# Content projections of both token halves side by side in one PSUM bank, in a three-stage transformer kernel

## Chip, cores and metric

The kernel runs on one core of one Trainium2 chip. The metric is the device time of one launch in microseconds (us). Engines: PE is TensorE, DVE is VectorE, ACT is ScalarE, POOL is GpSimd, SP is SyncE, which here only issues transfers.

## The reference

The input x is 8 batches of 1024 tokens by 256 channels. Per batch, with a layer norm ahead of each of the four blocks:

```python
x = x + attention_a(norm(x))   # one shared 16-wide q = k for all heads
x = x + ffn(norm(x))           # FP4-quantised activations and weights, 704 hidden
x = x + attention_b(norm(x))   # the block that the change touches
x = x + ffn(norm(x))

# attention_b: 16 heads, latents of 64 (kv) and 128 (q) channels
k_content = heads(kv_c @ W_kdec, 16);  q_content = heads(q_c @ W_qdec, 16)
k_rope = rope(heads(x @ W_krope, 32)); q_rope = rope(heads(q_c @ W_qrope, 32))
scores = causal(concat(q_content, q_rope) @ concat(k_content, k_rope).T / sqrt(48))
```

## The kernel before

Attention B works on groups of four heads, one group per phase, four phases per batch. A phase runs `attend(g)` for its group and, beside it, a list of side tasks of other work. PE, ACT, DVE and POOL each have a program in fixed order. That order is written by a planner at build time: every task yields a planned time before each step, and `side_by_side` merges the tasks by those times. On the chip each engine then runs its list strictly in that order and waits on semaphores. The planned length of a task (14.5 for `project`) and a stretch factor per phase fix the times. SP has a list of its own. Each phase ends with a barrier of all engines.

In a batch of the loop the side tasks are:

- first phase (g = 0): output product of attention B of the batch before (`out_b`), `project(1)`, all of that batch's second FFN. `attend` also has 48 score chunks for the row maxima here (M, lines L759 on PE and L1327 on DVE).
- second phase: `project(2)`, attention A of the next batch (`att_a`).
- third phase: `project(3)`, the first three tiles of the next batch's first FFN.
- fourth phase: the other five tiles, `latents`, `project(0)` for the next batch.

In each phase `attend` runs 48 exponential chunks (E): two matmuls on PE (L776 with the stacked q and k, L777 with the extra rows QX and KX), an exponential on ACT (L1086), and after every fourth chunk the value product (L741), four matmuls in four column tiles of 32. From the 33rd chunk on, maxima chunks X of the next group run between them. The row maxima come into QX by DVE at L1335 ahead of the first E.

`project(g)` makes q and k of group g. There are two sides (side 0 is q, side 1 is k) and two token halves c of 512 columns. For each half there is a rope product (L1024 and L1026 for side 0, L1032 for side 1, into banks B5 and B6) and a content product (L1037, into the low 64 partitions of bank B7). The order is rope, content, rope, content per side. A rope product goes on through DVE (two multiplies, L1483 and L1485), POOL (sum, L654), ACT (high half-precision part, L1204) and POOL (low part, L658). A content product goes through ACT (high part CHI, L1209) and DVE (low part CLO, L1492, which reads B7 and CHI). B7 is one buffer, so from the second on each content product waits for the low part before it, and a rope product waits for the DVE multiplies of the one before. Then `stack` on SP spills the parts to DRAM (L522, L525) and reads them back stacked (L528, L531).

The content parts that E needs beside the stack are copied on chip by `extras`, the first thing that SP does in a phase:

```python
sp.dma_start(QX[32:96, :], CLQ[:, :]).then_inc(extras_in, 16)
for s in range(G):
    sp.dma_start(KX[32 + 16 * s:48 + 16 * s, s, :],
                 CHK[16 * s:16 * s + 16, :]).then_inc(extras_in, 16)
```

The first E of a phase waits for all of them on PE, and ACT waits for them ahead of each content copy.

## Time and profile before

| | us |
|---|---|
| median of 3 timed runs | 4657.64 (4655.62 to 4665.99) |
| span of the profiled execution, first to last instruction | 4658.7 |
| PE busy | 3565.0 (77%) |
| DVE busy | 2906.1 (62%) |
| ACT busy | 1547.8 (33%) |
| POOL busy | 1382.0 (30%) |

For the profiled execution only the span is listed, no time around it. The span is 1.1 us above the median of the timed runs. A time within the program is counted from the start of the span. A busy share is a mean over stages with different limits, so each stage has to be read for itself. One batch of the loop takes about 557 us; the batch from 1352 to 1911 us is the one whose rows are shown.

### The profile page before, as it was taken

The numbers are of one execution on the slowest core, as the hardware profiler recorded it, in microseconds if no ns is written. First come the engines' busy times: TensorE is split into PE (matmuls) and PEld (weight loads), VectorE is DVE, ScalarE is ACT, GpSimd is POOL, SyncE is SP. The second block draws the span as 40 slices with busy tenths as digits, with TensorE's granted clock in tenths as the row PEclk, the third lists the DMA queues.
The fourth block names the chain that finished last, engine by engine and source line by source line (L and its number), as shares of the span: only waits on it lengthen the run. The fifth ranks groups of instructions, "written<-read, shape, count | busy, mean of one in ns | idle before, by whom it ended". The sixth has DMA issues, their size and how long they took to land.

```text
span 4658.7 us, 57579 instructions
## 1 busy us (share of the span) xinstructions
PE 3565.0 (77%) x20618; PEld 1884.0 (40%) x20618; DVE 2906.1 (62%) x7506; ACT 1547.8 (33%) x3130; POOL 1382.0 (30%) x1580
## 2 busy tenths in 40 slices
PE   3668877788777887788776887778877788778876
PEld 2333434344434444344343443434444344434323
DVE  5635584865838566585656757486583865749437
ACT  1213333333323333233332333333333333323341
POOL 1321132332414223241323413233141422324214
PEclk8779988899888998899988998889998899989887
DMA  1012101121020210202102111112101121020200
GB/s 57 1 34 74 29 19 35 32 62 34 3 58 10 62 35 3 67 1 62 35 3 67 40 31 28 35 32 62 35 3 35 32 62 34 3 66 1 71 19 10
DMA packets 96911, 160.62 MB, mean 34 GB/s; under 512 B 13905, under 2 KB 33233, under 8 KB 95569
## 3 DMA queue, kind: packets, MB, share of 16 engines
q1 hardware_dynamic: 96592, 156.60, 13.0%
q8 instruction: 172, 2.82, 0.2%
q14 instruction: 147, 1.20, 0.1%
HBM read 81.05 MB, written 58.72 MB: 30 GB/s over the span
## 4 chain that ended last, share of the span: by engine, by line
PE 33%; DVE 27%; issue 17%; POOL 12%; ACT 5%; DMA 4%; SPq 1%; POOLq 0%; DVEq 0%; another core or an unknown queue 0%; ACTq 0%
DVE NM L1327 5%; POOL HQ L683 5%; PE PS L1032 5%; POOL SC L678 3%; PE PS L926 3%; DMA BIG<-content_parts_d 3%; PE PS L807 2%; PE PS L741 2%; PE PS L776 2%; DVE SC L1273 2%; DVE ST L1239 2%; PE PS L777 2%; PE PS L1037 2%; PE PS L759 2%; PE PS L1011 2%
## 5 line engine op out<-in xcount | busy, mean ns | idle before, releaser
L1086 ACT ACTIVATE BIG<-PS 128x512 f32<-128x512 f32 (+3 forms) x1536 | 701.2, 489 | 928.2 <-PE PS L777 925.3
L1327 DVE TENSOR_REDUCE NM<-PS 128x1 f32<-128x512 f32 (+3 forms) x1536 | 803.8, 549 | 126.1 <-PE PS L762 108.0
L759 PE MATMUL PS<-BIG 128*128 128x512 f16 (+3 forms) x1536 | 498.0, 355 | 302.9 <-DVE NM L1327 210.9
L776 PE MATMUL PS<-BIG 128*128 128x512 f16 (+3 forms) x1536 | 514.7, 342 | 132.0 <-ACT BIG L1086 50.3
L926 PE MATMUL PS<-WGU_hi,SC 128*128 128x352 f16 x2048 | 500.2, 339 | 79.8 <-DVE SC L1447 67.4
L678 POOL TENSOR_TENSOR SC<-SC 128x352 f16<-128x352 f32 x256 | 238.9, 933 | 926.2 <-DVE SC L1282 926.2
L777 PE MATMUL PS<-QX,KX 128*128 128x512 f16 (+3 forms) x1536 | 508.6, 338 | 0.0
L630 POOL TENSOR_SCALAR_AFFINE_SELECT BIG<-BIG 128x512 f32<-128x512 f32 x256 | 165.0, 645 | 894.0 <-ACT BIG L1086 892.9
L654 POOL TENSOR_TENSOR SC<-SC 128x512 f32<-128x512 f32 x128 | 162.1, 1266 | 815.1 <-DVE SC L1485 815.1
L683 POOL TENSOR_TENSOR HQ<-SC,BMH 128x352 f16<-128x352 f16 x512 | 391.4, 786 | 20.1
L759 PEld LDWEIGHTS PS<-BIG 128*128 128x128 f16 x1536 | 152.7, 101 | 583.7 <-DVE NM L1327 411.0
L741 PE MATMUL PS<-BIG,VB 128*32 128x512 f32 (+3 forms) x3072 | 353.6, 534 | 18.9 <-POOL BIG L630 17.4
L776 PEld LDWEIGHTS PS<-BIG 128*128 128x128 f16 x1536 | 152.4, 100 | 483.1 <-ACT BIG L1086 200.3
L926 PEld LDWEIGHTS PS<-WGU_hi,SC 128*128 128x128 f16 x2048 | 201.2, 104 | 251.0 <-issue 71.3
L1163 ACT ACTIVATE SC<-PS 128x352 f32<-128x352 f32 x256 | 118.9, 464 | 537.7 <-PE PS L926 537.7
L971 PE MATMUL PS<-WD_hi,SC 128*128 128x256 f16 x1536 | 254.6, 287 | 44.9 <-ACT SC L1169 44.8
L1169 ACT ACTIVATE SC<-PS 128x768 f16<-128x768 f16 x256 | 207.4, 810 | 202.2 <-PE PS L959 196.6
L926 PE MATMUL PS<-WGU_lo,SC 128*128 128x352 f16 x1024 | 260.6, 339 | 0.0
L762 PE MATMUL PS<-TRI,IDB 128*128 128x128 bf16 x1024 | 237.1, 234 | 0.0
L1483 DVE TENSOR_TENSOR SC<-PS,COS 128x512 f32<-128x512 f32 x128 | 88.2, 689 | 200.2 <-PE PS L1026 141.2
L1444 DVE SCALAR_TENSOR_TENSOR SC<-SC,PS 128x352 f32<-128x352 f32 x256 | 132.6, 518 | 115.7 <-ACT SC L1163 104.0
L959 PE MATMUL PS<-IDH,HQ 128*128 128x128 f16 x1536 | 136.8, 229 | 76.1 <-POOL HQ L683 42.9
(188 smaller groups left out, 6214.6 us busy)
## 6 DMA issues: line engine op xcount, KB each, us to landing
BIG<-rope_parts_d SPq DMA_DIRECT2D x192, 256.0 KB, 3.8
rope_parts_d<-SC SPq DMA_DIRECT2D x128, 256.0 KB, 2.4
BIG<-content_parts_d SPq DMA_DIRECT2D x128, 128.0 KB, 5.4
XU<-n_L_attn_a_hidden_states SPq DMA_DIRECT2D x8, 1024.0 KB, 5.6
content_parts_d<-SC SPq DMA_DIRECT2D x64, 128.0 KB, 2.5
XV<-XU SPq DMA_DIRECT2D x8, 1024.0 KB, 4.8
out_y<-XV SPq DMA_DIRECT2D x8, 1024.0 KB, 4.5
content_parts_d<-CLQ SPq DMA_DIRECT2D x32, 128.0 KB, 2.6
```

The source lines that it names most:

```text
L678: po.tensor_tensor(HV, H1, H2, ALU.subtract).then_inc(h_rounded, 1)
L683: po.tensor_tensor(blocks(HQ[:, i % 2, j, 0:HH]), blocks(HV), spread(BMH[:, i % 2, 3 + j, :], HH // BLK), ALU.mult).then_inc(hq_parts, 1)
L741: last = mm(PS[32 * s:32 * s + 32, 3 + c, q0 - 512 * c:512], VB[:, g % 2, kt, s, :], PT[:, n % 2, s, 0:q1 - q0], start=(kt == 0), stop=(kt ...
L759: last = mm(o[:, 0:w], q[:, s, qt * P:(qt + 1) * P], kk[:, s, k0:k1], start=True, stop=not diagonal)
L762: last = mm(o[:, w - P:w], IDB[:, :], TRI[:, :], start=False, stop=True)
L776: mm(o[:, 0:q1 - q0], kk[:, s, kt * P:(kt + 1) * P], q[:, s, q0:q1], start=True, stop=False)
L777: mm(o[:, 0:q1 - q0], KX[:, s, kt * P:(kt + 1) * P], QX[:, q0:q1], start=False, stop=True).then_inc(e_psum, 1)
L926: last = mm(o[:, 0:HH], XQP[:, xh, at:at + P], WGU[wh][:, k, n0:n0 + HH], start=(n_mm == 0), stop=(n_mm == 5))
L971: last = mm(B7[:, 0:C], HQT[:, half, hh * 384 + j * P:hh * 384 + (j + 1) * P], WD[wh][:, 3 * half + j, :], start=(n_mm == 0), stop=(n_mm = ...
L1032: last = mm(o, w[:, k, g, :], XTB[:, k, cols], start=(k == 0), stop=(k == KC - 1))
L1086: ac.activation(PT[:, n % 2, s, 0:q1 - q0], ring(u, kind)[:, 0:q1 - q0], ACT.Exp, scale=SCALE_B).then_inc(e_done, 1)
L1327: ve.tensor_reduce(out, o[:, 0:k1 - k0], AX.X, ALU.max, negate=True).then_inc(m_done, 1)
```

## The change

Both halves of a content product go into one bank, half 0 into partitions 0 to 63 and half 1 into partitions 64 to 127, by two matmuls in two column tiles of 64. The high and the low part are then made once per side on 128 partitions instead of twice on 64. The order per side becomes rope, rope, content. CLQ and CHK hold both halves in the same way, so the copies of `extras` are cut by half (10 instead of 5), and so are the content reads of `stack` (14 stacked transfers instead of 10). The planned length of `project` goes from 14.5 to 13.5, which shifts the planned times of all that follows it in a phase.

```diff
-STACK_DMAS = 10
+STACK_DMAS, EXTRA_DMAS = 14, 10
+PJ_SIDE, PJ_ROPE, PJ_CONTENT = 5.2, 1.9, 3.5
-        CLQ = sb("CLQ", [RKV, T], F16)
-        CHK = sb("CHK", [RKV, T], F16)
+        CLQ = sb("CLQ", [P, 512], F16)
+        CHK = sb("CHK", [P, 512], F16)
-            return ("project", (g, beside), 14.5)
+            return ("project", (g, beside), 13.5)
 # extras, SP
-                sp.dma_start(QX[32:96, :], CLQ[:, :]).then_inc(extras_in, 16)
-                for s in range(G):
-                    sp.dma_start(KX[32 + 16 * s:48 + 16 * s, s, :],
-                                 CHK[16 * s:16 * s + 16, :]).then_inc(extras_in, 16)
+                for c in range(2):
+                    cols = slice(512 * c, 512 * c + 512)
+                    sp.dma_start(QX[32:96, cols], CLQ[64 * c:64 * c + 64, :]).then_inc(extras_in, 16)
+                    for s in range(G):
+                        at = 64 * c + 16 * s
+                        sp.dma_start(KX[32 + 16 * s:48 + 16 * s, s, cols], CHK[at:at + 16, :]).then_inc(extras_in, 16)
 # stack, SP
-                    sp.wait_ge(lo_ready, 2 * (side + 1))
+                    sp.wait_ge(lo_ready, side + 1)
-                        sp.dma_start(dst[96 + 16 * j:112 + 16 * j, :, :], content_parts_d[side, part, :, :]
-                                     .rearrange("(s p) t -> p s t", p=16)).then_inc(stacked, 16)
+                        for c in range(2):
+                            sp.dma_start(dst[96 + 16 * j:112 + 16 * j, :, 512 * c:512 * c + 512],
+                                         content_parts_d[side, part, c, :, :]
+                                         .rearrange("(s p) t -> p s t", p=16)).then_inc(stacked, 16)
 # project, PE
-                    else:
-                        if u >= 3:
-                            pe.wait_ge(lo_ready, u // 2)
-                        w, latent = (WQD, QC) if side == 0 else (WKD, KVT)
-                        last = mm(B7[0:64, :], w[:, 64 * g:64 * g + 64], latent[:, cols], start=True, stop=True)
+                    yield t0 + (1 + PJ_SIDE * side + PJ_CONTENT) * kf
+                    if side == 1:
+                        pe.wait_ge(lo_ready, 1)
+                    w, latent = (WQD, QC) if side == 0 else (WKD, KVT)
+                    for c in range(2):
+                        last = mm(B7[64 * c:64 * c + 64, :], w[:, 64 * g:64 * g + 64], latent[:, 512 * c:512 * c + 512],
+                                  start=True, stop=True, tile_position=(0, 64 * c))
 # project, ACT and DVE, once per side
-                        ac.activation(CHI[side][0:64, cols], B7[0:64, :], ACT.Copy).then_inc(hi_ready, 1)
+                        ac.activation(CHI[side], B7, ACT.Copy).then_inc(chi_ready, 1)
-                        ve.tensor_tensor(CLO[side][0:64, cols], B7[0:64, :], CHI[side][0:64, cols],
-                                         ALU.subtract).then_inc(lo_ready, 1)
+                        ve.tensor_tensor(CLO[side], B7, CHI[side], ALU.subtract).then_inc(lo_ready, 1)
```

The first place is PE in the loop's second phase, from the fifth E chunk on. Names: WKR and WKX are the rope weights of side 1, WQD and WKD the content weights, 64x512 is a content product, 32x512 the value product. Before:

```order
L1037 MATMUL PS<-QC,WQD 64x512
L776 MATMUL PS<-BIG 128x512
L777 MATMUL PS<-QX,KX 128x512
L1032 MATMUL PS<-XTB,WKR 128x512 x2
L776 MATMUL PS<-BIG 128x512
L777 MATMUL PS<-QX,KX 128x512
L1032 MATMUL PS<-XTB,WKX 128x512 x2
L776 MATMUL PS<-BIG 128x512
L777 MATMUL PS<-QX,KX 128x512
L741 MATMUL PS<-BIG,VB 32x512 x4
L1037 MATMUL PS<-KVT,WKD 64x512
L776 MATMUL PS<-BIG 128x384
```

The same place in the changed kernel, whose L785 and L786 are the E pair, L1041 side 1's rope and L1048 the content pair:

```order
L1041 MATMUL PS<-XTB,WKR 128x512 x2
L785 MATMUL PS<-BIG 128x512
L786 MATMUL PS<-QX,KX 128x512
L1041 MATMUL PS<-XTB,WKX 128x512 x2
L785 MATMUL PS<-BIG 128x512
L786 MATMUL PS<-QX,KX 128x512
L750 MATMUL PS<-BIG,VB 32x512 x4
L785 MATMUL PS<-BIG 128x384
L786 MATMUL PS<-QX,KX 128x384
L1041 MATMUL PS<-XTB,WKR 128x512 x2
L1041 MATMUL PS<-XTB,WKX 128x512 x2
```

The content product between the two rope products of side 1 is gone from there (it stands two E chunks behind the second one now). In the whole phase, eleven E chunks stood ahead of the last rope product (WKX of half 1) and three content products; now nine chunks and one content pair do.

The second place is DVE in the loop's first phase, from the first rope product of `project(1)`; NM is the row maxima, COS and SIN the rope multiplies, CLQ the content low part. Before:

```order
L1483 TENSOR_TENSOR SC<-PS,COS 128x512
L1485 TENSOR_TENSOR SC<-PS,SIN 128x512
L1327 TENSOR_REDUCE NM<-PS 128x1 x3
L1492 TENSOR_TENSOR CLQ<-PS,SC 64x512
L1483 TENSOR_TENSOR SC<-PS,COS 128x512
L1327 TENSOR_REDUCE NM<-PS 128x1
L1485 TENSOR_TENSOR SC<-PS,SIN 128x512
```

Now, with L1343 the maxima, L1499 and L1501 the multiplies and L1507 the low part:

```order
L1499 TENSOR_TENSOR SC<-PS,COS 128x512
L1501 TENSOR_TENSOR SC<-PS,SIN 128x512
L1343 TENSOR_REDUCE NM<-PS 128x1 x2
L1499 TENSOR_TENSOR SC<-PS,COS 128x512
L1343 TENSOR_REDUCE NM<-PS 128x1
L1501 TENSOR_TENSOR SC<-PS,SIN 128x512
L1343 TENSOR_REDUCE NM<-PS 128x1 x2
L1507 TENSOR_TENSOR CLQ<-PS,SC 128x512
```

The low part no longer stands between the two rope halves.

The third place is SP at the start of the loop's second phase. Before:

```order
L510 DMA QX<-CLQ 64x1024
L512 DMA KX<-CHK 16x1024 x4
L504 ISA
L504 DMA out_y<-XV 128x8x256
L542 DMA XV<-XU 128x2048
```

Now:

```order
L515 DMA QX<-CLQ 64x512
L518 DMA KX<-CHK 16x512 x4
L515 DMA QX<-CLQ 64x512
L518 DMA KX<-CHK 16x512 x4
L507 ISA
L507 DMA out_y<-XV 128x8x256
```

Five more transfers stand ahead of everything else of the phase.

## Rows read from the trace of the kernel before

**Rows 1.** Page: the chain that ended last, by engine.

```profile
PE 33%; DVE 27%; issue 17%; POOL 12%; ACT 5%; DMA 4%; SPq 1%; POOLq 0%; DVEq 0%; another core or an unknown queue 0%; ACTq 0%
```

**Rows 2.** Stretches: length, busy of PE, PEld, DVE, ACT, POOL, clock, DMA share, GB/s.

```profile
1400.00:1542.00 142.00, 107.40 (x765) 59.89 (x763) 121.21 (x322) 50.35 (x94) 57.55 (x68) 0.90 0.03 5
...
1552.00:1575.00 23.00, 22.85 (x96) 7.89 (x95) 8.97 (x18) 12.96 (x27) 10.25 (x11) 1.00 0.65 191
```

**Rows 3.** Chain of the second phase: start us, us, what.

```profile
1555.17 1.00 PE PS L1037 x2
1556.18 0.32 PE PS L776
1556.50 0.21 PE PS L777
...
1565.81 1.73 PE PS L1032 x4
1567.56 0.69 DVE SC L1483
1568.26 0.61 DVE SC L1485
...
1571.85 0.68 DVE SC L1492
1572.53 2.63 DVE ST L1239 x8
```

**Rows 4.** Timeline of PE, second phase; brackets: idle before and its releaser.

```profile
1549.06 0.10 PEld L776 LDWEIGHTS PS<-BIG 128*128 128x128 f16 x1 [1.17 <-DVE QX L1335]
...
1560.94 1.06 PE L741 MATMUL PS<-BIG,VB 128*32 128x512 f32 x8
...
1579.78 1.09 PE L796 MATMUL PS<-IDF,XN 128*128 128x128 f32 x4 [3.84 <-ACT XN L1098]
```

**Rows 5.** Timeline of SP's queue: extras of all four phases of the loop.

```profile
1352.43 5.62 SPq L512 DMA_DIRECT2D KX<-CHK  x4
...
1542.48 0.50 SPq L510 DMA_DIRECT2D QX<-CLQ  x1
1543.04 2.48 SPq L512 DMA_DIRECT2D KX<-CHK  x4
...
1663.29 0.49 SPq L510 DMA_DIRECT2D QX<-CLQ  x1
...
1778.46 0.49 SPq L510 DMA_DIRECT2D QX<-CLQ  x1
```

**Rows 6.** Timeline of SP and PE at the start of the last attention phase.

```profile
4474.68 0.49 SPq L510 DMA_DIRECT2D QX<-CLQ  x1
...
4479.25 0.58 PE L776 MATMUL PS<-BIG 128*128 128x512 f16 x1 [4.03 <-DMA KX<-CHK]
```

**Rows 7.** Timeline of PE: first E of the third and of the fourth phase.

```profile
1669.89 0.39 PE L776 MATMUL PS<-BIG 128*128 128x512 f16 x1 [1.79 <-DVE QX L1335]
...
1785.52 0.39 PE L776 MATMUL PS<-BIG 128*128 128x512 f16 x1 [0.60 <-DVE QX L1335]
```

**Rows 8.** Timeline of the first phase inside `project(1)`.

```profile
1371.01 0.60 ACT L1196 ACTIVATE VB<-PS 128x512 f32<-128x512 f32 x1 [4.13 <-PE PS L1011]
...
1376.89 0.57 ACT L1209 ACTIVATE SC<-PS 64x512 f16<-64x512 f32 x1
1377.49 0.68 DVE L1492 TENSOR_TENSOR CLQ<-PS,SC 64x512 f16<-64x512 f32 x1 [1.13 <-ACT SC L1209]
...
1379.30 0.67 DVE L1485 TENSOR_TENSOR SC<-PS,SIN 128x512 f32<-128x512 f32 x1
1380.02 1.98 PE L1032 MATMUL PS<-XTB,WKR 128*128 128x512 f32 x4 [0.23 <-DVE SC L1485]
```

**Rows 9.** Chain at the end of the fourth phase.

```profile
1892.20 0.16 PE PS L776
...
1904.57 5.50 DMA BIG<-content_parts_d
```

More of the change, by code:

```diff
@@ L651, in project @@
                     side, cols = n // 2, slice(512 * (n % 2), 512 * (n % 2) + 512)
[L652 removed]
+                    at = PJ_SIDE * side + PJ_ROPE * (n % 2)
+                    yield t0 + (at + 2.5) * k
                     pool.wait_ge(rope_parts, 2 * n + 2)
@@ L1013, in project @@
                 last.then_inc(vb_psum, 1)
-                for u in range(8):
-                    yield t0 + (1 + 1.4 * u) * kf
-                    side, c, rope = u // 4, (u % 4) // 2, u % 2 == 0
-                    cols = slice(512 * c, 512 * c + 512)
-                    if u == 0:
-                        pe.wait_ge(vb_ready, 1)
-                    if rope:
-                        if u >= 2:
-                            pe.wait_ge(rope_parts, u)
+                for side in range(2):
+                    for c in range(2):
+                        cols = slice(512 * c, 512 * c + 512)
+                        n = 2 * side + c
+                        yield t0 + (1 + PJ_SIDE * side + PJ_ROPE * c) * kf
+                        if n == 0:
+                            pe.wait_ge(vb_ready, 1)
+                        else:
+                            pe.wait_ge(rope_parts, 2 * n)
                         if side == 0:
                             mm(B5, WQR[:, g, :], QC[:, cols], start=True, stop=True)
-                            yield t0 + (1.3 + 1.4 * u) * kf
+                            yield t0 + (1.4 + PJ_SIDE * side + PJ_ROPE * c) * kf
                             last = mm(B6, WQX[:, g, :], QC[:, cols], start=True, stop=True)
@@ L1197, in project, with ropes, contents @@
                               ACT.Copy).then_inc(vb_ready, 1)
[L1198 to L1206 removed]
+                def ropes():
+                    for n in range(4):
+                        side, cols = n // 2, slice(512 * (n % 2), 512 * (n % 2) + 512)
+                        yield t0 + (3.2 + PJ_SIDE * side + PJ_ROPE * (n % 2)) * k
+                        act.wait_ge(rope_ready, n + 1)
+                        ac.activation(RHI[side][:, cols], RT[:, 2 * (n % 2), :], ACT.Copy).then_inc(rhi_ready, 1)
+                def contents():
+                    for side in range(2):
+                        yield t0 + (2.0 + PJ_SIDE * side + PJ_CONTENT) * k
+                        act.wait_ge(pj_psum, 3 * side + 3)
                         if beside:
[L1208 to L1209 removed]
+                            act.wait_ge(extras_in, 16 * EXTRA_DMAS)
+                        ac.activation(CHI[side], B7, ACT.Copy).then_inc(chi_ready, 1)
+                yield from side_by_side(ropes(), contents())
             whole_program(act, {"attend": attend, "att_a": att_a, "out_b": out_b, "ff": ff, "latents": latents,
```

52 lines of the change are left out of this document (22 added, 30 removed).

## The prediction

> **What bounds the kernel now.** I began with the page's chain: a third of it is PE, a quarter DVE, and "issue" 17% [rows 1], so no engine bounds the whole and each phase has to be read by itself. The stretches by time came next. Inside `project` in the second phase PE is busy 22.85 of 23.00 us at full clock while DVE works 8.97; in the rest of the first phase it is DVE, with 121.21 of 142.00, that has hardly a gap [rows 2].
>
> The chain of the second phase then says what the end of `project` sets free. PE works through its list without a gap up to the last rope product (which starts at 1565.81 and takes 1.73). Behind that come the two DVE multiplies (0.69 and 0.61), POOL, ACT, the content low part L1492 and only then L1239, the statistics of the next task, at 1572.53 [rows 3]. They gate the phase: PE comes to L796, the first transposes of `att_a`, and sits idle 3.84 us until ACT has normalised x [rows 4]. So in this phase time taken out ahead of the last rope product is worth its full length, and a content product behind it is worth nothing, since it runs while DVE, POOL and ACT finish the rope.
>
> Last I looked at the start of a phase, because the change puts transfers there. The first E begins 6.58 us after SP's first issue in the second phase (1542.48 to 1549.06), 6.60 in the third and 7.06 in the fourth, released each time by DVE's QX, not by a transfer [rows 4, 5, 7]. In the last attention phase, where PE has nothing else to do, it begins 4.57 us after the first issue and is released by the KX copies [rows 6]. Extras thus have about 2.0 to 2.5 us to spare in the other three.
>
> **The change part by part.**
>
> *Content products on PE.* One costs 1.00 us, and the E matmul behind it 0.32 where the next takes 0.21, so I count 0.10 on top and 1.10 for the slot [rows 3]. The trace has no pair of 64-column tiles. The nearest row is the value product, eight instructions in four column tiles of 32, which takes 1.06 us for eight [rows 4]: four tiles cost what one product costs, so they run side by side. I price a pair at 1.10; the other end is 2.10, one after the other. Three slots stood ahead of the last rope product, one pair does now: 2.2 us less, or 1.2 at the other end.
>
> The Trainium skill has a rule against such a change: TensorEngine Tiling (Array Packing), Key Properties, says that a change of the tiling mode, not of the tile alone, drains TensorE. The content product had 64 columns before as well, so by that rule the mode changes half as often, and the two tiles of a pair need no drain between them. The trace agrees as far as it goes, by the 0.10 us behind L1037; with the row's drain two slots less are worth 2.2 us, as in the sum, and with none 2.0, which would shrink the sum by 0.2 us in each of the phases.
>
> *Content parts on ACT and DVE.* A copy of 64x512 takes 0.57 us on ACT and one of 128x512 0.60; on DVE 0.68 against 0.67 [rows 8]. Twice the partitions cost nothing, so each project loses two ACT copies (1.1 us) and two DVE subtractions (1.4 us). Neither engine is what the second and third phases wait for inside `project`, so there I count nothing. Its cover is PE's work; with that gone it would be worth up to 1.4.
>
> *Extras.* Five issues take 3.04 us (1542.48 to 1545.52) [rows 5]. Five more make the last copy land 3.04 us later. From the last attention phase that puts the first E at 4.57 + 3.04 = 7.6 us after the phase's first issue, if a copy of half the length lands no sooner. It is late by 1.0 us in the second and the third phase and 0.55 in the fourth [rows 4 to 7]. In the first phase 48 maxima chunks come before E, and nothing waits. PE waits there with the rest of its list, `project`'s products included, behind it: the delay counts fully in phases two and three. In the fourth the next thing behind it is an FFN product whose result DVE takes up later, so I count 0 to 0.55. In the last attention phase nothing hides it: 3.0 us, once. The batch store, the move of XU and the next load are issued 3 us later too; the statistics that need the load come far behind them. The bounds of the price: 0 if half-length copies issue at half the price (1.5 us for five, all hidden), and above, the first phase's own row, where four issues took 5.62 instead of 2.48 [rows 5]. I take the 2.48, the row of a phase in which E waits soon after.
>
> *Second phase.* Content -2.2. Two E chunks of 384 columns fewer stand ahead of the last rope product; a chunk of 512 is 0.22 + 0.21 [rows 3], three quarters of it 0.32, so -0.64. First E late: +1.03. Sum -1.8.
>
> *Third phase.* Content -2.2, one chunk fewer -0.32, first E late +1.01. But only one E chunk (0.43) stands between side 1's two rope products now, where DVE needs 1.30 plus about 0.06 of handover to free B5 and B6: PE waits +0.93 that the content product used to fill. Sum -0.6.
>
> *First phase.* Here the stall was DVE's order: L1492 waits 1.13 us for ACT and takes 0.68, the second half's multiplies queue behind it, and PE's L1032 is released by L1485 at 1380.02 [rows 8]. With the low part behind them, the multiplies follow PE: one content slot less, but the maxima reductions between them stay. It is worth at least 0 and at most 1.8 (1.13 + 0.68); since PE then fills with a pair ahead of L1032, I take 0.8.
>
> *Fourth phase.* The two E matmuls between the halves of side 1 (0.16 each [rows 9]) go, one E chunk (0.43) now stands inside the first rope product, and the first E is 0 to 0.55 late. At the end SP issues four content reads where it issued two; the last landed 5.50 us after its issue [rows 9]. Two more issues of 0.43 lengthen that by 0 (the data is the limit) to 0.9. I take +0.3, between -0.3 and +1.6.
>
> *Sum.* A loop batch: -0.8 - 1.8 - 0.6 + 0.3 = -2.9. Seven batches have all four: -20.3. The eighth has -0.8, then two phases in which only attention follows `project`: two slots less against the late E, -1.2 each, of which I take half since nothing waits for statistics there, and +3.0 in the last: +1.0. The project ahead of the first batch runs alone, with the same DVE stall: -0.8. Together -20. Against the profiled execution that is 4658.7 - 20 = 4638.7; the median of the runs is 1.1 below that execution, so 4637.6.
>
> The planner's new times also shift E chunks by one against the FFN and `att_a` steps everywhere. I have no price for that and put it into the range, as 1 us per phase either way in the worst case (31 us).
>
> **The rivals.**
>
> 1. *As summed*, 4625 to 4648. Chance 0.50.
>
> 2. *More.* The extras stay hidden and the DVE time counts in the first phase, which is bound by DVE: 1.0 + 1.0 back, and 1.4 more in the first phase, so a batch gives -2.9 - 3.4 = -6.3, the last phase's 3.0 stays out, and the end is -20 - 24 - 3 = -47: 4611. For it speaks DVE's 121 of 142 us; against it the 4.57 us of the last phase, measured with five copies. 0.13.
>
> 3. *Given back.* The gain ahead of the statistics is lost to what follows: E chunks taken from in front of L796 must run behind it, and a later chain (POOL's and DVE's of the FFN) sets the end. The 3.84 us of idle PE speak against it in the second phase, nothing does in the third. Without those two phases' gains the sum is -20 + 7 x 2.4 = -3: 4654. 0.15.
>
> 4. *The pair does not overlap.* +1.0 per project ahead of the last rope product, 31 times: 4637.6 + 31 = 4669. The value product's 1.06 for eight speaks against it. 0.04.
>
> 5. *Slower through the extras.* Place: the first E of phases two to four. Mechanism: SP's ten issues take longer than twice five, as four took 5.62 in the first phase. It decides from 2.9 / 3 = 1.0 us more per phase; with 1.5 us more the batch is at +1.6 and the end at 4637.6 + 7 x 4.5 = 4669, with the full 3.1 at 4703. For it: the 5.62 row, and more issues to fetch. Against: the second phase, with 2.48 for the same four. 0.18.
>
> **How the numbers follow.** The likeliest is the sum, 4637.6. The range takes it, rivals 2 and 3 whole or in part, and the planner's shifts, and stops short of rival 5's middle: 4609 to 4664, which leaves out rival 4, two thirds of rival 5 and the end of rival 2. The likeliest case's own range is 4625 to 4648. A change of 0.2% (9.3 us) is about what can be told here from none: faster means below 4648.3, slower above 4667. Faster takes case 1, rival 2 and a little of rival 3: 0.64. Within: most of 3, the start of 5: 0.19. Slower: 0.17.
>
> **What would show it.** After: the content pair's four instructions in about 1.07 us; ACT and DVE content parts at 0.6 and 0.7 with half the count; the first E of phases two to four released by KX copies, about 7.6 us after SP's first issue, and 3 us later than now in the last phase; the wait at L796 still there and L796 about 1.8 us earlier in its phase; a wait of about 0.9 us ahead of side 1's second rope product in the third phase; a fourth phase of unchanged length. The prediction is wrong if extras take clearly more than 6.1 us to issue, if the pair takes 2, or if the phases after their `project` part end no earlier than now.

## The result, and the profile after

The changed kernel takes 4739.55 us (median of 4 runs, 4734.24 to 4740.65), the kernel before 4659.95 in the same comparison: a ratio of 1.0164, 95% interval 1.0150 to 1.0179. It is slower, by 1.6%; I had forecast 4637.6 with an upper end of 4664.

The page of the changed kernel, busy times and then the chain that ended last by engine:

```profile
PE 3592.9 (76%) x20618; PEld 1904.5 (40%) x20618; DVE 2857.7 (60%) x7442; ACT 1519.6 (32%) x3066; POOL 1381.4 (29%) x1580
...
PE 35%; DVE 28%; issue 14%; POOL 10%; ACT 6%; DMA 4%; SPq 3%; POOLq 0%; DVEq 0%; another core or an unknown queue 0%; ACTq 0%
```

DVE and ACT have 64 instructions fewer each, as the change meant, and less to do (DVE 48 us, ACT 28 us). PE has the same 20618 instructions and is busy 28 us longer with them. It should have been busy less: the 256 instructions of the content products take 69 us where they took 139, since the two of a pair overlap, so all the rest takes 98 us longer. That is the first hint at PE's clock, as no other instruction was added.

The four phases of the batch shown, which begin at SP's first copy of the extras. Columns: stretch, length, busy of PE, PEld, DVE, ACT, POOL, granted clock as a share of 2.4 GHz, DMA share, GB/s. Before:

```profile
1351.88:1542.48 190.60, 145.52 (x921) 80.21 (x921) 150.36 (x391) 58.46 (x111) 67.22 (x76) 0.89 0.09 22
1542.48:1663.29 120.81, 106.70 (x546) 58.92 (x546) 61.18 (x145) 44.59 (x99) 21.58 (x26) 0.94 0.21 59
1663.29:1778.46 115.17, 88.05 (x523) 40.89 (x523) 79.33 (x210) 42.67 (x83) 42.91 (x46) 0.90 0.14 35
1778.46:1910.79 132.33, 99.35 (x583) 53.59 (x583) 65.23 (x186) 46.81 (x96) 39.19 (x46) 0.87 0.13 30
```

After:

```profile
1366.10:1562.15 196.05, 148.20 (x921) 82.21 (x921) 148.09 (x389) 56.78 (x109) 67.27 (x76) 0.86 0.08 21
1562.15:1681.17 119.02, 103.84 (x546) 58.63 (x546) 60.27 (x143) 43.73 (x97) 21.60 (x26) 0.96 0.22 60
1681.17:1801.06 119.89, 91.90 (x523) 41.87 (x523) 77.85 (x208) 41.77 (x81) 42.91 (x46) 0.85 0.14 33
1801.06:1935.63 134.57, 100.25 (x583) 54.26 (x583) 63.42 (x184) 46.59 (x94) 39.12 (x46) 0.86 0.12 30
```

The second phase is 1.8 us shorter, as the sum had it. The first is 5.5 us longer, the third 4.7 and the fourth 2.2, and in the three the granted clock is lower. Over all eight batches the same cut gives +43.4 us for the first phases, -4.2 for the second, +32.4 for the third, +11.0 for the fourth and -4.5 ahead of the first batch: 78.1, all of the 78.2 us between the spans. In the records PE's clock stands at either 1.00 or 0.50 (2.4 or 1.2 GHz), so a stretch's time at the low level is twice its length times what its clock lacks of 1. That makes, to a few us, 291 us of low clock in the first phases before and 385 after, and 166 and 277 in the third.

The third phase shows where it falls. In each kernel the rows are the 12 us ahead of the phase, its first 3 and the next 10, with the columns as above. Before:

```profile
1651.29:1663.29 12.00, 9.40 (x62) 6.94 (x61) 3.66 (x10) 2.58 (x7) 0.64 (x1) 1.00 0.00 0
1663.29:1666.29 3.00, 2.28 (x17) 2.15 (x18) 0.18 (x1) 0.60 (x1) 0.00 (x0) 1.00 0.30 68
1666.29:1676.29 10.00, 8.21 (x25) 2.63 (x25) 4.38 (x6) 3.34 (x6) 3.12 (x3) 1.00 0.03 8
```

After:

```profile
1669.17:1681.17 12.00, 8.90 (x61) 6.42 (x58) 3.34 (x10) 2.74 (x8) 0.63 (x1) 1.00 0.01 2
1681.17:1684.17 3.00, 2.48 (x16) 2.29 (x16) 0.17 (x1) 0.46 (x1) 0.00 (x0) 0.73 0.13 33
1684.17:1694.17 10.00, 7.90 (x12) 2.88 (x13) 2.41 (x3) 1.64 (x4) 2.42 (x2) 0.50 0.06 16
```

PE was a little less busy ahead of the barrier (8.90 of 12 us where it had been 9.40); three us into the phase the clock is down, and in the next ten PE gets through 12 instructions where it had got through 25. In the first 20 us of the seven third phases of the loop the clock was 1.00 each time before, and 0.66 to 0.74 each time after.

The steps that I had priced one by one can be read in the timeline (start us, us, engine, line, operation, tiles; in brackets the idle time before and its releaser). The lines are those of the changed kernel: L1041 is side 1's rope, L1048 the content pair, L785 the first E matmul, L1223 and L1507 the content parts, L1255 the statistics, L805 the transposes of `att_a`. PE, second phase, third phase, last attention phase:

```profile
1583.23 1.88 PE L1041 MATMUL PS<-XTB,WKX 128*128 128x512 f32 x4
...
1585.69 1.08 PE L1048 MATMUL PS<-KVT,WKD 128*64 128x512 f32 x4
...
1597.33 1.08 PE L805 MATMUL PS<-IDF,XN 128*128 128x128 f32 x4 [3.36 <-ACT XN L1110]
...
1690.26 0.61 PE L785 MATMUL PS<-BIG 128*128 128x512 f16 x1 [1.90 <-DVE QX L1351]
...
1703.60 1.98 PE L1041 MATMUL PS<-XTB,WKR 128*128 128x512 f32 x4 [0.95 <-DVE SC L1501]
...
4561.36 0.58 PE L785 MATMUL PS<-BIG 128*128 128x512 f16 x1 [6.96 <-DMA KX<-CHK]
```

ACT and DVE of the second phase:

```profile
1588.35 0.58 ACT L1223 ACTIVATE CHK<-PS 128x512 f16<-128x512 f32 x1
```

```profile
1588.96 0.69 DVE L1507 TENSOR_TENSOR SC<-PS,CHK 128x512 f16<-128x512 f32 x1 [2.53 <-ACT CHK L1223]
1589.57 2.70 DVE L1255 BATCH_NORM_STATS2 ST<-XU 128x6 f32<-128x256 f32 x8
```

SP, the extras of the third phase:

```profile
1681.17 0.52 SPq L515 DMA_DIRECT2D QX<-CLQ  x1
1681.73 2.48 SPq L518 DMA_DIRECT2D KX<-CHK  x4
1684.26 0.59 SPq L515 DMA_DIRECT2D QX<-CLQ  x1
1684.89 2.49 SPq L518 DMA_DIRECT2D KX<-CHK  x4
```

The pair's four instructions take 1.08 us. The ten issues take 6.2. In the last attention phase the first E comes 4561.36 - 4553.75 = 7.61 us after SP's first issue. The wait ahead of side 1's second rope product in the third phase is 0.95. L805 comes 35.2 us into the second phase where L796 came at 37.3 [rows 4], and its wait is still there. The first E comes 7.59 us after SP's first issue in the second and in the fourth phase, as the sum had it. What was not priced is in the third phase's first E: it comes at 9.1 us and is released by DVE's QX, not by a transfer. The matmuls ahead of it run at the low clock (the projection of the values L1020, 16 matmuls of 64 columns, takes 2.48 us there and 1.99 before; the first rope product L1033 takes 2.07 and took 1.13).

### The profile page after: what moved, and what is told of

Read it like the earlier page. It is cut to its first block, busy times and chain, and to the rows that moved or that the text cites. A ratio compares the mean times of both kernels' runs of the same rounds, so it can differ in the third digit from the quotient of the medians.

```text
span 4736.9 us, 57684 instructions
## 1 busy us (share of the span) xinstructions
PE 3592.9 (76%) x20618; PEld 1904.5 (40%) x20618; DVE 2857.7 (60%) x7442; ACT 1519.6 (32%) x3066; POOL 1381.4 (29%) x1580
## 3 DMA queue, kind: packets, MB, share of 16 engines
q1 hardware_dynamic: 121680, 156.62, 12.8%
## 4 chain that ended last, share of the span: by engine, by line
PE 35%; DVE 28%; issue 14%; POOL 10%; ACT 6%; DMA 4%; SPq 3%; POOLq 0%; DVEq 0%; another core or an unknown queue 0%; ACTq 0%
DVE NM L1343 5%; PE PS L1041 5%; POOL HQ L692 4%; PE PS L816 3%; PE PS L859 3%; PE PS L935 3%; POOL SC L687 3%; PE PS L750 3%; DMA BIG<-content_parts_d 2%; PE PS L785 2%; PE PS L786 2%; DVE SC L1289 2%; PE PS L1033 2%; DVE ST L1255 2%; ACT XN L1110 2%
## 5 line engine op out<-in xcount | busy, mean ns | idle before, releaser
L1343 DVE TENSOR_REDUCE NM<-PS 128x1 f32<-128x512 f32 (+3 forms) x1536 | 803.8, 549 | 135.7 <-PE PS L771 90.7
L768 PE MATMUL PS<-BIG 128*128 128x512 f16 (+3 forms) x1536 | 498.4, 357 | 300.3 <-DVE NM L1343 216.9
L785 PE MATMUL PS<-BIG 128*128 128x512 f16 (+3 forms) x1536 | 525.5, 350 | 137.1 <-ACT BIG L1098 53.3
L935 PE MATMUL PS<-WGU_hi,SC 128*128 128x352 f16 x2048 | 513.1, 347 | 64.8 <-DVE SC L1463 52.3
L786 PE MATMUL PS<-QX,KX 128*128 128x512 f16 (+3 forms) x1536 | 520.6, 347 | 0.0
L785 PEld LDWEIGHTS PS<-BIG 128*128 128x128 f16 x1536 | 154.9, 101 | 489.3 <-ACT BIG L1098 226.6
L1499 DVE TENSOR_TENSOR SC<-PS,COS 128x512 f32<-128x512 f32 x128 | 88.5, 692 | 435.1 <-PE PS L1035 268.7
L980 PEld LDWEIGHTS PS<-WD_hi,SC 128*128 128x128 f16 x1536 | 147.9, 103 | 118.9 <-ACT SC L1181 84.3
```

Source lines behind the costliest of these rows:

```text
L768: last = mm(o[:, 0:w], q[:, s, qt * P:(qt + 1) * P], kk[:, s, k0:k1], start=True, stop=not diagonal)
L785: mm(o[:, 0:q1 - q0], kk[:, s, kt * P:(kt + 1) * P], q[:, s, q0:q1], start=True, stop=False)
L786: mm(o[:, 0:q1 - q0], KX[:, s, kt * P:(kt + 1) * P], QX[:, q0:q1], start=False, stop=True).then_inc(e_psum, 1)
L935: last = mm(o[:, 0:HH], XQP[:, xh, at:at + P], WGU[wh][:, k, n0:n0 + HH], start=(n_mm == 0), stop=(n_mm == 5))
L980: last = mm(B7[:, 0:C], HQT[:, half, hh * 384 + j * P:hh * 384 + (j + 1) * P], WD[wh][:, 3 * half + j, :], start=(n_mm == 0), stop=(n_mm = ...
L1343: ve.tensor_reduce(out, o[:, 0:k1 - k0], AX.X, ALU.max, negate=True).then_inc(m_done, 1)
```

## The experiments

Fifteen kernels ran. The phases are compared by the sums of their eight lengths in the profiled executions, against the profiled execution of before; "low" is the time at the low clock, worked out as above. Each kernel has one profiled execution. That of before, 4658.7 us, lies at the fast end of the runs that before had in the four later comparisons (4656 to 4685, medians 4670 to 4674), and before_fill, whose ratio is 0.9999, has phase sums 13 us above it. Some 10 us in a phase sum are therefore no difference by themselves; where sums and ratio disagree, the ratio counts.

| kernel | ratio (95% interval) | first, us | low in first | third, us | low in third |
|---|---|---|---|---|---|
| before | 1 | 0 (1415) | 291 | 0 (883) | 166 |
| changed | 1.0164 (1.0150 to 1.0179) | +43.4 | 385 | +32.4 | 277 |
| len145 | 1.0004 (0.9992 to 1.0016) | +16.1 | 311 | +12.3 | 211 |
| len145_second | 1.0110 (1.0084 to 1.0136) | +39.1 | 380 | +20.9 | 229 |
| before135 | 1.0133 (1.0104 to 1.0162) | +41.8 | 379 | +20.3 | 204 |
| halves | 1.0092 (1.0065 to 1.0120) | +33.4 | 357 | +30.2 | 267 |
| before_tail | 1.0072 (1.0055 to 1.0088) | +3.3 | 290 | +35.8 | 270 |
| before_extras10 | 1.0051 (1.0035 to 1.0068) | +2.1 | 293 | +18.6 | 216 |
| len145_halves | 0.9996 (0.9982 to 1.0010) | +17.2 | 315 | +10.6 | 239 |
| middle | 0.9850 (0.9834 to 0.9867) | +0.7 | 287 | -19.2 | 161 |
| before135_first | 1.0079 (1.0049 to 1.0109) | +37.3 | 358 | +1.1 | 172 |
| middle135 | 0.9957 (0.9939 to 0.9975) | +19.6 | 337 | +7.1 | 205 |
| middle155 | 0.9940 (0.9920 to 0.9961) | +9.9 | 338 | -10.1 | 193 |
| after_fill | 1.0137 (1.0116 to 1.0158) | +33.8 | 357 | +13.7 | 193 |
| before_fill | 0.9999 (0.9988 to 1.0010) | +5.5 | 298 | +10.0 | 162 |
| len145_fill | 1.0014 (1.0003 to 1.0026) | +18.7 | 327 | +2.9 | 172 |
| middle_fill | 0.9841 (0.9822 to 0.9860) | -3.7 | 283 | -19.0 | 148 |

### The planned length

len145 is the changed kernel with the planned length of before.

```diff
-            return ("project", (g, beside), 13.5)
+            return ("project", (g, beside), 14.5)
```

> The changed kernel with only the planned length of project put back from 13.5 to 14.5 in every phase, so that the tasks behind it stand at their old planned times. Theory A (planner): the 80 us are lost by the lists that the new length merged otherwise (first phase +5.4 us a batch in its FFN, third +4.6 by TensorE's clock after a changed end of the second, fourth +1.6 in the latents). It expects the first phase back at 188 to 191 us, the third at 114 to 116, the fourth near 132.5, and the whole at 4630 to 4660, near the old 4660 less what the prediction's steps are worth. Rival B (extras and the rope, rope, content order themselves cost it): the length changes little, the whole stays at 4720 to 4745.

4673.59 us against 4670.53, no difference. One number in the planner, which adds and removes no work, was 1.6% of the time. But it isn't all, since the 20 us that I had promised didn't come: the second phases gained 10.9 us over the eight batches and the fourth 1.6, and the first lost 16.1 and the third 12.3. The third phases of the loop took 116.6 to 119.1 us, where theory A had 114 to 116.

len145_second keeps 14.5 for the second phase's `project` alone.

```diff
-            return ("project", (g, beside), 13.5)
+            return ("project", (g, beside), 14.5 if g == 2 else 13.5)
```

> The changed kernel with the planned length 14.5 in the second phase alone (project(2)), 13.5 elsewhere. Its list puts the last output product of attention A back between the two transposes ahead of the barrier. Theory A says that TensorE then comes over the barrier at its full clock, so that the third phase, whose own list stays as in the changed kernel, goes from 120 back to about 115 us, the first and the fourth stay long: 8 x 4.6 = 37 us less, about 4703. Rival B: the third phase is long because its first E waits for ten extras and because two rope products follow on each other; then it stays at 119 to 121 us and the whole at 4735 to 4745.

1.0110: a third of the loss is back, but the first phases keep their +39.1, so they are a matter of their own. The third phases took 118.4 to 120.0 us, so theory A's return to 115 did not come, although PE was busy 9.40 of the 12 us ahead of each of them, as before.

before135 is the kernel before, with the new planned length and nothing else of the change.

```diff
-            return ("project", (g, beside), 14.5)
+            return ("project", (g, beside), 13.5)
```

> The kernel before with only the planned length of project changed from 14.5 to 13.5: nothing of the content products, the extras or the order within project is touched. Theory A expects most of the loss here as well, 4700 to 4745, with the first phase at 193 to 196 us. Rival B expects no change, 4655 to 4665.

1.0133. With no content pair and five extras the kernel loses almost as much as by the whole change, and in the first phases the same (+41.8 against +43.4). before135_first restricts it to `project(1)`:

```diff
-            return ("project", (g, beside), 14.5)
+            return ("project", (g, beside), 13.5 if g == 1 else 14.5)
```

> The kernel before with the planned length 13.5 in the first phase alone (project(1)). Theory A (the FFN's chain and the maxima merge worse there): the first phase goes from 188 to 192 to 195 us in every batch of the loop and in the last, 7 x 4 to 6 = 28 to 42 us, ratio 1.006 to 1.009; the other phases keep their lengths. If the first phase is long in the changed kernel because of something that comes over from the fourth phase, it stays at 188 and the ratio at 1.000.

+37.3 us in the first phases and 1.1 in the third; 1.0079. So most of the first phase's loss, 37.3 us of 43.4, comes from the merged order of `project(1)` with E and FFN steps.

### The extras

halves gives the copies of half 1 a semaphore of their own, so that the first E waits for five copies as before.

```diff
+                    ex = extras_in if c == 0 else extras_in1
-                            pe.wait_ge(extras_in, 16 * EXTRA_DMAS)
+                            pe.wait_ge(extras_in, 16 * 5)
+                        if i == G:
+                            pe.wait_ge(extras_in1, 16 * 5)
```

> The changed kernel with the extras of the two halves on two semaphores: the first E waits for the five transfers of half 0 alone, the fifth for those of half 1. The first E of the second and fourth phase should start at about 6.6 to 7.1 us after SP's first issue instead of 7.6, that of the last attention phase at 4.6. Theory A: worth 1 us in the second phase, 0 to 0.6 in the fourth, 3 once at the end, 10 to 18 us in all, about 4725. Rival B (late extras are the loss): 40 us or more, below 4700.

1.0092 against the changed kernel's 1.0164: about 0.7% back, some 33 us, more than theory A's 10 to 18 and less than B's 40. The second phases have 12.7 us of it, the first 10.0 and the fourth 7.4, and the third keeps +30.2. The 10 us of the first phases cannot be the wait for extras, as 48 maxima chunks stand ahead of E there; they go with 28 us less of low clock. So the late extras look like a real cost in the second phase, yet the third, where I had priced them the same, doesn't show it.

before_extras10 goes the other way: the kernel before, with its five copies cut into ten.

```diff
-                sp.dma_start(QX[32:96, :], CLQ[:, :]).then_inc(extras_in, 16)
+                for c in range(2):
+                    cols = slice(512 * c, 512 * c + 512)
+                    sp.dma_start(QX[32:96, cols], CLQ[:, cols]).then_inc(extras_in, 16)
```

> The kernel before with only the extras cut into halves: ten transfers instead of five, all waited for by the first E. The prediction's price is 1.0 us in the second and third phase, 0 to 0.55 in the fourth, 3.0 once: 15 to 22 us. Theory D (late first E lets the clock fall): the third phase loses 2 to 4 us more through a clock of 0.75 or so, 30 to 45 us in all. If extras cost nothing here, the whole stays within 5 us.

1.0051, which is 27 us, between the 15 to 22 of the prediction's prices and theory D's 30 to 45: +10.8 us in the second phases (+11.2 in the seven of the loop, 1.6 each; I had taken 1.03), and +18.6 in the third. The third phase of the batch shown, same three stretches as above:

```profile
1664.75:1676.75 12.00, 9.41 (x62) 6.95 (x61) 3.67 (x10) 2.58 (x7) 0.63 (x1) 1.00 0.01 1
1676.75:1679.75 3.00, 2.27 (x17) 2.09 (x17) 0.18 (x1) 0.60 (x1) 0.00 (x0) 0.77 0.13 33
1679.75:1689.75 10.00, 8.31 (x14) 2.35 (x15) 3.09 (x4) 2.41 (x4) 2.42 (x2) 0.56 0.06 16
```

The 12 us ahead of the barrier are those of the kernel before, to 0.01 us of PE's busy time, and the clock falls here all the same, ahead of the first E, so the late extras of the third phase cannot be the reason of the fall.

len145_halves has both repairs.

> The changed kernel with both repairs: planned length 14.5 and the extras of the two halves on two semaphores. If the planner's lists and the late first E are all that spoiled it, the prediction's other steps are left: the second phase 2 us or more shorter than before, the third back at 115 us with a clock near 1.00, and the whole 20 to 40 us below before, ratio 0.991 to 0.996. If the clock in the third phase falls for another reason, the third phase stays at 117 and the ratio at 0.997 to 1.000.

4665.62 us, 0.9996. It doesn't win either: the second phases are 17.3 us shorter and the fourth 8.5, the first 17.2 longer and the third 10.6.

### The order ahead of the barrier

In the changed kernel the last output product stands ahead of the last value product at the end of the second phase. before_tail puts that order into the kernel before, by one planned time:

```diff
-                        yield t0 + (45.2 + 2 * qt) * kf
+                        yield t0 + ((45.2 if qt < NT - 1 else 44.42) + 2 * qt) * kf
```

> The kernel before with one thing moved: on TensorE, at the end of each second phase, the last output product of attention A (four matmuls) stands ahead of the last value product and of the eight transposes, as in the changed kernel, instead of between the transposes. Theory C (the clock): the gap at the barrier then finds TensorE less busy, the granted clock falls to its lower level at the start of the third phase, as in the changed kernel (0.66 to 0.74 over its first 20 us, against 1.00 before), and the third phase goes from 115 to 118 to 120 us: 7 x 3 to 5 = 21 to 35 us more, 4690 or so. Rival D: the clock falls there only because the first E comes later; then the third phase stays at 115 and the time does not move.

A handful of matmuls change places, none is added, and the kernel is 0.7% slower (1.0055 to 1.0088). All of it but 12.8 us is in the third phases, which begin so:

```profile
1658.97:1670.97 12.00, 8.60 (x56) 6.04 (x55) 2.97 (x9) 2.56 (x7) 0.64 (x1) 0.97 0.01 1
1670.97:1673.97 3.00, 2.96 (x14) 2.97 (x15) 0.18 (x1) 0.00 (x0) 0.00 (x0) 0.50 0.29 66
1673.97:1683.97 10.00, 7.62 (x14) 2.32 (x14) 2.41 (x3) 1.82 (x3) 1.56 (x2) 0.50 0.03 7
```

### The content pair between the ropes

middle is len145_halves with the content pair ahead of the second rope product (rope, content, rope), instead of behind it.

```diff
-PJ_SIDE, PJ_ROPE, PJ_CONTENT = 5.2, 1.9, 3.5
+PJ_SIDE, PJ_ROPE, PJ_CONTENT = 5.2, 1.9, 1.4
...
+                yield from side_by_side(ropes(), contents())
```

> As the kernel with both repairs, but each side's order is rope, content pair, rope. The pair fills TensorE's wait for the DVE multiplies between the rope products, and behind the last rope product no content copy and low part are left on the way to the statistics: the copy was made before. The statistics of the next task should start about 2 us earlier than with rope, rope, content in the second and third phase (3 us or so behind the last rope product's end instead of 5). If the gain ahead of the statistics carries to the phase's end: 2 us x 3 phases x 7 batches = 40 us below the kernel with both repairs, ratio 0.983 to 0.99. If it is given back later, no difference.

4603.02 us, 0.9850, the first version that beats both kernels. It takes 26.0 us off the second phases, 19.2 off the third and 10.1 off the fourth. In the changed kernel the statistics stood behind the low part L1507, which waited 2.53 us for ACT's copy L1223. The pair itself had ended at 1586.77; the copy came later because it stands behind the rope's high part L1215 in ACT's list, and that waited for POOL's sum:

```profile
1586.52 1.27 POOL L663 TENSOR_TENSOR SC<-SC 128x512 f32<-128x512 f32 x1 [2.14 <-DVE SC L1501]
```

```profile
1587.82 0.63 ACT L1215 ACTIVATE SC<-SC 128x512 f16<-128x512 f32 x1 [1.47 <-POOL SC L663]
```

In middle the copy L1235 is made ahead of the last rope product's chain, and the low part L1519 waits for nothing:

```profile
1547.64 0.58 ACT L1235 ACTIVATE CHK<-PS 128x512 f16<-128x512 f32 x1
```

The statistics L1267 begin 25.2 us into the second phase, against 27.4 in the changed kernel and 30.0 before [rows 3]:

```profile
1551.25 0.69 DVE L1511 TENSOR_TENSOR SC<-PS,COS 128x512 f32<-128x512 f32 x1 [5.54 <-PE PS L1046]
1551.86 0.68 DVE L1513 TENSOR_TENSOR SC<-PS,SIN 128x512 f32<-128x512 f32 x1
1552.46 0.68 DVE L1519 TENSOR_TENSOR SC<-PS,CHK 128x512 f16<-128x512 f32 x1
1553.05 2.70 DVE L1267 BATCH_NORM_STATS2 ST<-XU 128x6 f32<-128x256 f32 x8
```

Not all of the 1.5% is this order's doing. Against len145_halves, which differs by the order alone, the second phases are 8.7 us shorter, 1.3 each in the loop, and the fourth 1.6. Another 46 us are in the third phases (29.8, with 78 us less of low clock) and the first (16.5, with 28 less). So that the ratio came out where it was expected (0.983 to 0.99) was in good part luck.

Its third phases also show the clock by itself. Four took 111.8 us and three 114.9 or 115.0. One of each kind, the three stretches:

```profile
1632.63:1644.63 12.00, 9.40 (x62) 6.94 (x61) 3.66 (x10) 2.58 (x7) 0.64 (x1) 1.00 0.00 1
1644.63:1647.63 3.00, 2.28 (x17) 2.15 (x18) 0.18 (x1) 0.60 (x1) 0.00 (x0) 1.00 0.15 38
1647.63:1657.63 10.00, 8.12 (x26) 2.84 (x26) 4.29 (x6) 2.91 (x5) 3.45 (x3) 1.00 0.06 17
2180.94:2192.94 12.00, 9.40 (x62) 6.94 (x61) 3.66 (x10) 2.58 (x7) 0.64 (x1) 1.00 0.01 2
2192.94:2195.94 3.00, 2.28 (x17) 2.15 (x18) 0.18 (x1) 0.60 (x1) 0.00 (x0) 0.84 0.13 33
2195.94:2205.94 10.00, 8.31 (x15) 2.23 (x15) 2.41 (x3) 1.82 (x3) 2.43 (x2) 0.54 0.06 16
```

It is the same code, with the same 9.40 us of work in the 12 ahead; the clock falls in the one and not in the other, and the phase is 3.1 us longer where it falls. The Trainium skill has a sentence on that: TensorE: Matmul & The Clock Gate, Part 1, says that the chip's look at TensorE's activity is free-running and doesn't start with the kernel, so that the same matmuls can meet it at another moment. These two rows agree.

middle135 and middle155 change its planned length to 13.5 and to 15.5.

> The kernel with the order rope, content pair, rope and the extras in halves, with the planned length 13.5 instead of 14.5. If a shorter planned length costs by itself in this program, as in the kernel before (+1.3%), it loses 30 to 70 us against the same kernel with 14.5 (4603), above 4633. If what was lost there was the accident of one merged order, it can come out on either side of 4603, within 30 us.

> The same kernel with the planned length 15.5. If a longer planned length is better by itself, below 4595. If the result only depends on how the lists happen to merge, either side of 4603 by 10 to 60 us. It is also the candidate for a faster version.

0.9957 and 0.9940: both 0.9 to 1.1% slower than middle. Both lose in the first phase (+18.9 and +9.2 against middle), in the third (+26.3 and +9.1) and in the fourth (+14.9 and +18.4).

### The clock alone

What was open by then was whether the low clock causes the loss or goes with it. Four kernels got three idle matmuls, in the wait between PE's arrival at the end of the second phase and its release into the third. They write bank B6, and nothing reads what they leave there.

```diff
             eng.drain().then_inc(arrived, 1)
+            if eng is FILLER.get("pe") and p in (5, 9):
+                for _ in range(3):
+                    nc.tensor.matmul(B6, IDF[:, :], QC[:, 0:512], start=True, stop=True)
             eng.wait_ge(released[p % 2], 1)
```

> The changed kernel with three idle matmuls added (128x512 in fp32, into a bank that nothing reads) on PE between its arrival at the end of the second phase and its release into the third, where it waits 1.47 us. Nothing else is touched. In the changed kernel the granted clock falls from 1.00 to 0.50 within three us of that place, in every batch, and the third phases took 119.8 to 120.9 us against 115.1 before. Theory A, the clock falls because PE worked too thinly ahead of the barrier, and the low clock is what the third phase lost: it stays at 1.00, the first E comes at about 7.6 us after SP's first issue instead of 9.1 to 9.6, and each third phase is 3 to 5 us shorter, 21 to 32 us in all: a median of 4708 to 4720, 1.010 to 1.013 of before. Theory B, the low clock is only a companion and the phase is longer because of the late extras and the merged order: no gain, and 0 to 0.3 us per batch for the added matmuls, 4739 to 4742.

> The kernel before with the same three idle matmuls at the same place. Its clock is 1.00 there already. Both theories: what the matmuls themselves cost, 0 to 0.3 us in each of eight second phases, a ratio of 1.000 to 1.001, unless they change at which point the clock falls elsewhere, in which case A allows more in either direction and B does not.

> The changed kernel with the planned length 14.5, and the three idle matmuls. Its third phases took 116.6 to 119.1 us at a clock of 0.74 to 0.91 in their first 20 us. A: the clock stays at 1.00 there and they take 115 to 116, 12 to 20 us in all, a median of 4654 to 4662 and a ratio of 0.996 to 0.998. B: 4673 to 4676, as without them.

> The version with the content pair between the two rope products, and the three idle matmuls. Its third phases took 111.8 us at a clock of 1.00 in four batches and 114.9 at 0.74 in three, with the same work ahead of the barrier in all seven. A: 1.00 in all seven, 3.1 us less in three of them, a median of about 4594 and a ratio of 0.983. B: no change beyond the noise, 0.985.

In the changed kernel the clock is 1.00 now through the start of all seven third phases. In five it stays there; in the other two it falls between four and five us into the phase, for some three and a half. The fourth batch, same stretches, and then PE's rows with its first E (L791):

```profile
2240.73:2252.73 12.00, 10.23 (x64) 7.10 (x62) 3.34 (x10) 2.75 (x8) 0.64 (x1) 1.00 0.01 2
2252.73:2255.73 3.00, 2.92 (x17) 1.79 (x15) 0.18 (x1) 0.00 (x0) 0.00 (x0) 1.00 0.13 33
2255.73:2265.73 10.00, 7.41 (x27) 2.74 (x27) 3.70 (x5) 2.91 (x5) 2.73 (x3) 1.00 0.06 16
```

```profile
2251.41 2.84 PE L396 MATMUL PS<-QC,IDF 128*128 128x512 f32 x6
2254.32 1.99 PE L1026 MATMUL PS<-WVD,KVT 128*128 128x64 f32 x16
...
2261.00 0.39 PE L791 MATMUL PS<-BIG 128*128 128x512 f16 x1 [1.90 <-DVE QX L1357]
```

The matmuls stand ahead of seven third phases (the last batch has none). These took 119.8 to 120.9 us and take 117.6 now in four batches, 116.9 in the first, and 119.5 and 119.6 in the two with the later fall: 15.6 us less in the seven, though work was added. So the low clock is a cause, and theory B is out for the third phase. The first E comes 8.27 us into the phase, where it came at 9.1. The size was not as I had it. Three matmuls in fp32 are six instructions and take 2.84 us where I had taken 1.5, and the projection of the values behind them (L1026) starts 1.59 us into the phase instead of 0.03. before_fill has the price of it, third phases of 115.8 to 116.8 us instead of 115.2, 8.8 in the seven. If they cost the same in the changed kernel, the clock was worth 15.6 + 8.8 = 24 us of the 36 by which the seven third phases were longer than before. The fourth phases then gave back 11.4 (+22.4 against +11.0, with 355 us at the low clock against 309), so that the whole run gained only 0.27%, with intervals that overlap; it is the phases that decide here, not the ratio.

before_fill is 0.9999, as both theories said. len145_fill took 9.4 us off the third phases and lost 3.5 in the second and 3.8 in the fourth: 1.0014. The third phases thus went theory A's way, but the whole did not: its median of 4675.04 us lies in theory B's 4673 to 4676, and not at A's 0.996 to 0.998. In middle_fill the clock stood at 1.00 in all seven starts and the seven lengths became one, 113.2 to 113.5 us, 1.5 above the 111.8 of middle's good batches, so that the seven together gained nothing. Its 0.9841 isn't distinct from middle's 0.9850.

## Why the prediction was wrong

**What came out as priced.** The pair is 1.08 us for 1.10. ACT takes 0.58 and DVE 0.69 for twice the partitions, with half the count. Ten issues take 6.2 us, and the first E of the last attention phase comes at 7.61 us (7.6). The 0.95 us wait for DVE in the third phase is there (0.93). The batch shown has a second phase shorter by 1.8 us, just the sum; over the seven batches with `att_a` it is not: +0.5 in all where the sum had -12.6, as two batches have a second phase of 123.3 and 123.4 us (the eighth brought the other -4.7). Rival 4 (the pair doesn't overlap) and rival 5's mechanism (issues slow down) are refuted by these rows, though the time lies beyond rival 5's.

**The step that failed** is the last of the sum: "The planner's new times also shift E chunks by one against the FFN and `att_a` steps everywhere. I have no price for that and put it into the range, as 1 us per phase either way in the worst case". The kernel before with that edit alone costs 1.33% (before135), 63 us of before's 4671, where I had allowed 31. With the length restored (len145) the change comes out at no difference, so the 20 us of the sum did not come there either.

**Behind that step stood an assumption that I never wrote down:** that PE's instructions last as long after as before. The terms were counts times durations, PE's for the most part from a stretch that had 1.00 [rows 2]. Under the new orders the clock stood at 0.50 at places where it had stood at 1.00, and there PE's instructions take up to twice as long. In the first phase it happens at more than one place. The same stretches, 85 to 95 us into the first phase, of before:

```profile
1436.88:1441.88 5.00, 2.17 (x22) 1.26 (x17) 4.14 (x10) 1.02 (x1) 2.72 (x4) 1.00 0.01 3
1441.88:1446.88 5.00, 5.00 (x35) 2.54 (x34) 3.13 (x10) 2.99 (x6) 1.85 (x3) 1.00 0.00 0
```

and of after:

```profile
1451.10:1456.10 5.00, 2.91 (x26) 1.47 (x24) 4.79 (x12) 0.49 (x1) 3.35 (x3) 1.00 0.00 0
1456.10:1461.10 5.00, 5.00 (x26) 2.67 (x27) 1.97 (x6) 2.55 (x5) 2.86 (x4) 0.66 0.02 3
```

Both second rows are busy for 5.00 us of 5.00, the one with 35 instructions, the other with 26. Ahead of the fall PE was busier than before (2.91 us of 5 against 2.17), so a thinner PE just ahead is not what these rows show. In the table the first phases follow their low clock: 94 us more of it goes with 43.4 us, 67 with 37.3 (before135_first), 20 with 16.1, 2 with 2.1, -4 with 0.7. Half of a low stretch is what it costs if PE is what counts there, and the column is near that in most rows (middle155, 47 with 9.9, is the worst). For the first phase this is a correlation and the rows at one place; no run held its clock up.

**The single terms against it.** First phase: the gain of 0.8 didn't come. In the batch shown the last rope product of `project(1)` ended 0.2 us later into its phase than before and the last low part began 0.7 us later, not sooner. Third phase: -0.6 was too good. In after_fill the phases at full clock take 117.6, less 1.3 for the added matmuls 116.3, still 1.1 us above before, so with the clock at the phase's start set aside this term and the planner's shifts in it were 1.7 off; no run parts the two. Fourth phase: +0.3 became +1.9 to +3.9 in six of the seven batches; how much of it is clock I don't know, as its low time is only 9 us more. The late E: 1.6 us per second phase by before_extras10, for 1.03. In the last attention phase the first E did come 3.0 us later, but the phase was 0.9 us shorter (183.15 for 184.02), at a mean clock of 0.82 for 0.78: nothing shows the 3.0 us at its end.

**The content pair's place** was the gain that I missed. I had counted a content product behind the last rope product as free, because DVE, POOL and ACT finish the rope meanwhile. PE's time for it is free there, as it was gone 1 us ahead of ACT's rope part. But the statistics stand behind the content low part, and with the product at the end the low part needs a copy that comes behind POOL's sum and the rope part in ACT's list. With the product between the ropes that chain no longer stands ahead of the statistics: they come 2.2 us sooner than in the changed kernel, and in the third phase the pair fills PE's wait of 0.95 us as well.

**The rivals.** None of the five was it. Rival 3 (the gain is given back to what follows) comes nearest to the changed kernel with its length restored; no run shows that a later chain took it, and the third phases had 45 us more of low clock there (211 against 166).

**Still open.** Which of the shifted matmuls starts the low stretches of the first phase, and whether its whole loss is clock. How much of middle's gain would stay if the clock fell at the same places in both kernels. Why the kernel before met the high clock in seven third phases of seven, where before_extras10, with equal work in the 12 us ahead, met it in none.

## What to carry to other kernels

A planner's number that only changes an order needs a price of its own, and the cheapest way to it is the kernel before with that number alone. Write the granted clock beside every duration, and for each stretch that PE sets ask what the sum becomes at the other level. When a change leaves PE's instruction count as it was and its busy time grows, look at the clock by stretch before any wait. When one result gates the next task, look at what stands ahead of each of its steps in every engine's fixed order: here ACT's content copy stood behind a step that waited for POOL, and making the content pair between the rope products took it out of that queue.

## What the runs showed of the hardware

- PE's clock fell from 1.00 to 0.50 where no wait of PE was long. In the 12 us ahead of the changed kernel's third phase the longest idle times are 0.81 and 1.47 us, and PE was busy 8.90 us. In before_tail, with 8.60 and a wait of 1.80, it fell sooner.
- It doesn't depend on the program alone: equal work (9.40 us of 12) met the high clock in four batches of one kernel and the low one in three, 3.1 us per phase apart. Changes upstream move a phase in time, and may move this outcome with it. The 23 runs that before had in the last comparison spread from 4656.9 us at a mean clock of 0.895 to 4684.5 at 0.887, so small differences in the table may be no more than that.
- One order of a few matmuls cost 0.7% of the time, one planner number 1.3%, and both without one instruction more.
- Filler matmuls kept the clock at 1.00 through the start of all 28 third phases of the four kernels that had them; in three of the 28 it fell a few us later. 2.84 us of them in a wait of 1.33 us cost 1.3 us per phase (before_fill).
